# A recommendation tower: squares on ScalarE, another load order, and ScalarE's copies in another order

### Which function is being tuned?

```python
def _cin_layer(h0, h, W):                     # W: (F0 * Fi, K)
    Wr = W.reshape(h0.shape[1], h.shape[1], W.shape[1])
    return jnp.einsum('bid,bjd,ijk->bkd', h0, h, Wr)
e = jnp.stack([tbl_0[ids[:, 0]], ..., tbl_38[ids[:, 38]]], axis=1)   # (2048, 39, 32) float32
conv1 = _cin_layer(e, e, W1)                  # W1: (39 * 39, 128)
conv2 = _cin_layer(e, conv1[:, :64, :], W2)   # W2: (39 * 64, 128)
z = jnp.sum(jnp.concatenate([conv1[:, 64:, :], conv2], axis=1), axis=2)
h = jnp.concatenate([z, dense_ctx], axis=1)   # (2048, 192 + 16)
h = jnp.maximum(h @ W_top1 + b_top1, 0.0)     # 512
h = jnp.maximum(h @ W_top2 + b_top2, 0.0)     # 256
y = h @ W_top3                                # (2048, 1)
```

### What was edited?

The square of array 0 (39 rows), VectorE's second instruction in chunk `REST`, becomes an activation of ScalarE with a semaphore of its own. Arrays are loaded in the order 0, 3, 1, 2 instead of 1, 2, 0, 3 in every quarter. In quarters 1 and 2 ScalarE's order is as before, with the square added behind the factor of array 0; in quarters 0 and 3 the Gram's first copy now stands ahead of that factor. VectorE's transposition of the hidden layer stands behind chunk 4 instead of 2 in quarter 2, and the sum of z1 behind chunk 6 of quarter 2.

```diff
-LOAD_ORDER = (1, 2, 0, 3)
+LOAD_ORDER = (0, 3, 1, 2)
-HIDDEN_TURN_AT = 2
+HIDDEN_TURN_AT = (2, 2, 4, 2)
+Z1_SUM_AT = (2, 6)
...
+                if into == 0:
+                    dve.wait_ge(squared, n + 1)
                 if c == REST:
                     nc.vector.tensor_tensor(bufs[into][0:FIELDS, :], factor[0:FIELDS, :],
-                                            bufs[1][SHIFTED:SHIFTED + FIELDS, :], ALU.mult)
-                    nc.vector.tensor_tensor(bufs[into][SHIFTED:SHIFTED + FIELDS, :], factor[0:FIELDS, :],
-                                            bufs[0][0:FIELDS, :], ALU.mult).then_inc(products, 1)
+                                            bufs[1][SHIFTED:SHIFTED + FIELDS, :], ALU.mult).then_inc(products, 1)
...
+            def square(n):
+                if n >= TOTAL:
+                    return
+                if n >= SETS:
+                    act.wait_ge(summed, CHUNKS * (n - SETS) + REST + 1)
+                bufs = pairs[n % SETS]
+                nc.scalar.activation(bufs[PRODUCTS[REST][2]][SHIFTED:SHIFTED + FIELDS, :], bufs[0][0:FIELDS, :],
+                                     ACT.Square).then_inc(squared, 1)
...
+                if q == 0:
+                    hold(ahead, 2)
+                    spread_x(t, 0, (0, 1))
+                    take_gram(n - 1, 0)
+                    hold(ahead + 1, 0)
+                    square(ahead + 1)
+                    take_gram(n - 1, 1)
+                    hold(ahead + 1, 1)
+                    spread_x(t, 0, (2, 3))
+                elif q == 1:
+                    hold(ahead, 2)
+                    if t:
+                        take_z(t - 1)
+                    hold(ahead + 1, 0)
+                    square(ahead + 1)
+                    take_gram(n - 1, 0)
+                    hold(ahead + 1, 1)
+                    take_gram(n - 1, 1)
+                elif q == 2:
...
+                    hold(ahead + 1, 0)
+                    square(ahead + 1)
+                    take_gram(n - 1, 0)
+                    hold(ahead + 1, 1)
+                    take_gram(n - 1, 1)
+                    spread_x(t, 1, (2, 3))
+                else:
+                    hold(ahead, 2)
...
+                    take_gram(n - 1, 0)
+                    hold(ahead + 1, 0)
+                    square(ahead + 1)
+                    hold(ahead + 1, 1)
+                    take_gram(n - 1, 1)
...
             def sum_products(n, c):
                 pe.wait_ge(products, CHUNKS * n + c + 1)
+                if c == REST:
+                    pe.wait_ge(squared, n + 1)
```

More of the change, by code:

```diff
@@ L183, in dlrm_tower @@
         held = sem("factor_held")
+        squared = sem("squares_ready")
         products = sem("products_ready")
@@ L329, in _ @@
                 turned = n - 1 - LEAD
[L330 to L337, removed]
-                    turn_hidden(turned)
-                if n - LEAD > QUARTERS and (n - LEAD) % QUARTERS == 1:
-                    sum_z1((n - LEAD) // QUARTERS - 1)
+                if n == TOTAL:
+                    turn_hidden(turned)
+                    break
+                if q == 0:
+                    turn_x(t)
+                for c in range(CHUNKS):
+                    multiply(n, c)
+                    if c == HIDDEN_TURN_AT[q] and turned >= 0:
+                        turn_hidden(turned)
+                    if (q, c) == Z1_SUM_AT and t:
+                        sum_z1(t - 1)
             turn_hidden(TOTAL - 1)
@@ L379, in take_gram @@
             def take_gram(n, s):
+                if n < 0:
+                    return
                 act.wait_ge(aux_ready, AUX["gram", n, s])
@@ L430, in _ @@
                     hold(n, m)
+                square(n)
             hold(LEAD, 0)
+            square(LEAD)
             hold(LEAD, 1)
@@ L435, in _ @@
                 ahead = n + LEAD
-                if ahead < TOTAL:
+                if q == 0:
                     hold(ahead, 2)
[L438 to L447, removed]
-                    hold(ahead + 1, 0)
-                if n:
+                    spread_x(t, 0, (0, 1))
+                    take_gram(n - 1, 0)
+                    hold(ahead + 1, 0)
+                    square(ahead + 1)
[8 more added lines that the diff above has]
+                    square(ahead + 1)
                     take_gram(n - 1, 0)
-                if ahead + 1 < TOTAL:
                     hold(ahead + 1, 1)
-                if n:
                     take_gram(n - 1, 1)
-                if q % 2 == 0:
-                    spread_x(t, q // 2, (2, 3))
+                elif q == 2:
+                    hold(ahead, 2)
+                    spread_x(t, 1, (0, 1))
+                    if t and t % PAIR == 0:
+                        take_top1(t - 1)
+                    hold(ahead + 1, 0)
[6 more added lines that the diff above has]
+                    hold(ahead, 2)
+                    if t and t % PAIR == 0:
+                        take_top2(t - 1)
+                        take_y(t - 1)
+                    take_gram(n - 1, 0)
[3 more added lines that the diff above has]
+                    take_gram(n - 1, 1)
             for s in range(GRAM_STEPS):
```

### What does the profiler show before the change?

How to read it: one execution, slowest core, us unless ns; L and a number is a source line. 1 busy time by engine, 2 the same in 40 slices (tenths; PEclk the granted TensorE clock), 3 DMA queues, 4 the chain that set the end, 5 groups by cost and what they waited for, 6 DMA issues and landing times. The chain is left out here.

```text
span 912.4 us, 25539 instructions
## 1 busy us (share of the span) xinstructions
PE 756.7 (83%) x10784; PEld 511.4 (56%) x10784; DVE 684.8 (75%) x614; ACT 548.3 (60%) x938; POOL 589.4 (65%) x628
## 2 busy tenths in 40 slices
PE   0006279888998999999997999999988999799977
PEld 0002146546675667566674766566755767476756
DVE  2017489596879889898889887978879878988820
ACT  0002177574767677776766676757767676767651
POOL 6777777777777777777777777777777777200000
PEclk9998579999999999999999999999999999999988
DMA  5257586878788877886888778897888788865300
GB/s 160 42 112 173 130 209 155 209 166 186 172 199 195 203 174 195 207 208 166 192 194 200 182 169 194 196 200 173 193 214 190 167 192 201 205 163 158 99 1 1
DMA packets 146790, 153.89 MB, mean 169 GB/s; under 512 B 105138, under 2 KB 116004, under 8 KB 146292
## 3 DMA queue, kind: packets, MB, share of 16 engines
q1 hardware_dynamic: 126436, 141.86, 62.1%
q0 software_dynamic: 19968, 10.26, 9.0%
q10 hardware_dynamic: 272, 0.14, 0.1%
HBM read 141.94 MB, written 15.47 MB: 173 GB/s over the span
## 5 line engine op out<-in xcount | busy, mean ns | idle before, releaser
L265 POOL DMA_INDIRECT x_rows<-in_tbl,ids_sb x624 | 589.2, 944 | 192.5 <-issue 189.9
L305 DVE TENSOR_TENSOR array<-held_ps,array 117x1024 f32<-117x1024 f32 x256 | 300.8, 1214 | 21.9 <-ACT held_ps L347 15.4
L347 ACT ACTIVATE held_ps<-array 117x1024 f32<-117x1024 f32 x192 | 195.8, 1020 | 176.7 <-DMA array<-x_fields 110.1
L480 PE MATMUL hidden_ps<-pairs,w_pair 117*32 117x256 f32 (+1 forms) x3072 | 207.7, 402 | 71.5 <-DVE pairs L305 68.5
L480 PE MATMUL hidden_ps<-array,w_pair 117*32 117x256 f32 x4096 | 258.2, 394 | 0.0
L305 DVE TENSOR_TENSOR pairs<-held_ps,array 117x1024 f32<-117x1024 f32 x128 | 153.8, 1202 | 115.0 <-DMA array<-x_fields 86.3
L498 PE MATMUL aux_ps<-x_diag,hx 64*128 64x80 f32 x2048 | 147.9, 285 | 76.7 <-ACT gram_x L347 44.2
L498 PEld LDWEIGHTS aux_ps<-x_diag,hx 64*128 64x128 f32 x2048 | 128.1, 192 | 131.6 <-ACT gram_x L347 58.5
L480 PEld LDWEIGHTS hidden_ps<-array,w_pair 117*32 117x32 f32 x4096 | 129.3, 114 | 94.5 <-issue 18.5
L480 PEld LDWEIGHTS hidden_ps<-pairs,w_pair 117*32 117x32 f32 (+1 forms) x3072 | 96.0, 114 | 139.2 <-issue 77.3
L347 ACT ACTIVATE gram_h<-aux_ps 64x320 f32<-64x320 f32 x256 | 110.1, 430 | 71.1 <-PE aux_ps L498 62.4
(11 more groups left out here) (23 smaller groups left out, 170.7 us busy)
## 6 DMA issues: line engine op xcount, KB each, us to landing
array<-x_fields SPq DMA_DIRECT2D x768, 156.0 KB
x_rows<-in_tbl,ids_sb POOLq DMA_INDIRECT x624
x_fields<-x_rows SPq DMA_DIRECT2D x64, 80.0 KB
x_fields<-x_fields SPq DMA_DIRECT2D x16, 320.0 KB
x_fields<-x_rows SPq DMA_DIRECT2D x64, 76.0 KB
w_second<-in_w_pairs SPq DMA_DIRECT2D x1, 1280.0 KB
w_final<-in_w_final SPq DMA_DIRECT2D x1, 640.0 KB
wt<-in_w_top SPq DMA_DIRECT2D x1, 512.0 KB
```

The lines of the kernel that those rows point to most:

```text
L265: pool.indirect_dma_start(out=x_rows[p][:, f * DIM:(f + 1) * DIM], out_offset=None, in_=tables[f], in_offset=bass.IndirectOffsetOnAxis(ap= ...
L305: nc.vector.tensor_tensor(bufs[into][0:rows, :], factor[0:rows, :], bufs[sbuf_m][0:rows, :], ALU.mult).then_inc(products, 1)
L347: return nc.scalar.activation(out, in_, ACT.Copy)
L480: last = nc.tensor.matmul(hidden_ps[n % 2][KTILE * g:KTILE * (g + 1), h * half:(h + 1) * half], w_pair[0:rows, c, h * KTILE:(h + 1) * KTIL ...
```

### How fast was the old version?

| | before |
|---|---|
| time, median of 3 runs | 919.76 us (912.03 to 920.18) |
| time of the profiled execution | 914.56 us |
| its span | 912.4 us |
| busy: PE, PEld | 756.7 us (83%), 511.4 us (56%) |
| busy: DVE | 684.8 us (75%) |
| busy: ACT | 548.3 us (60%) |
| busy: POOL | 589.4 us (65%) |
| data moved | 153.89 MB, mean 169 GB/s |

### What was predicted before the run?

The gather, 48.9 us a tile and ending near 782 us, was taken as the bound; 16 us more put the last transposition near 798 instead of 821, saving 23 of 919.8 us: about 897 us, range 880 to 914.

### Did it help?

The kernel now needs 1.1% less time.

| | before | after |
|---|---|---|
| time, median of 4 runs | 919.95 us (912.03 to 920.18) | 906.6 us (905.21 to 906.97) |
| ratio to before | | 0.9886, 95% interval 0.9843 to 0.993 |
| profiled execution, its span | 914.56 us, 912.4 us | 906.93 us, 904.8 us |
| busy: DVE | 684.8 us | 609.6 us |
| busy: ACT | 548.3 us | 615.5 us |

Faster by 1.1% by the ratio (the medians lie 13.35 us, 1.5%, apart), where 2.5% was forecast. The profile of before shows one of its quicker executions, so the two traces differ by only 7.6 us. Medians are of all runs; ratios leave out those that a disturbance made over 1.5% longer than the kernel's fastest. The waits of a kernel are those of one execution.

What follows compares the result with a forecast made beforehand.

Steps and rivals of the forecast that it cites:

- the load order: VectorE's waits for loaded arrays: loading arrays 0 and 3 first should remove most of 25.5 us (400 us of the middle).
- the gather is the floor: GpSimd's gathers never wait for the rest; products can drop to 48.9 us a tile, but not below.
- the end after the gather, estimated at 16 us: Last tile: a load and a quarter's products put the last transposition near 798 instead of 821 us, saving 23 us.
- the pace to be won, read as 51.2 against 48.9 us a tile: VectorE's transposition of x, once a tile, lags the gather, about 39 us behind at the last tile.
- what the squares are worth: Second 39-row product leaves VectorE: 1.22 us a quarter, 77.9 us in all; ScalarE gets some 65 us.
- the path that was named as the way to a slower time: ScalarE's squares delay Gram copies, TensorE's waits double (about 30 us more), VectorE waits for factors: about 940 us; slower, 0.09.

Runs made afterwards that it cites:

- short gathers: Kernel before with 29 of 39 fields gathered, the other 10 fields of x held constant: 884.45 us, ratio 0.9637; the same edit in the changed kernel: 851.04 us, ratio 0.9264.

### Why was the prediction right in its direction and wrong in its size?

**The main cause.** The kernel became 1.1% faster (ratio 0.9886; medians 919.95 and 906.6 us) by its new orders of loads and copies, and not by moving the squares. The load order alone, put on the kernel before, gave 906.53 us (ratio 0.9862, 0.9767 to 0.9958), within its interval as much as the whole change. The move that looked largest, the squares from VectorE to ScalarE, gave nothing that can be seen: with them put back the changed kernel took 908.56 us (0.9889), and alone they cost 1.35% (929.19 us, 1.0135). It did not become faster by more because the gather is a floor and the steps behind the last gather take 28.6 us, not the 16 us of the forecast.

What the load order does is plainest at the first tile. Arrays 0 and 3, which the first product takes, now come first, and the first product of its fourth quarter starts at 113.6 us instead of 117.9 (113.8 with the load order alone). So 4.4 of the 9.9 us between the two traces were won by the second tile's transposition, and 5.5 over the 14 tiles behind it. No single wait carries the 5.5 in the changed kernel: VectorE's waits for arrays and factors even rose from 88.8 to 140.3 us (130 to 780 us) while its work fell by 54.8. The parts do not add up: without the new load order the changed kernel still had 0.9886. That each of these sets runs into the gather's pace would explain it, but is not shown: in the traced executions, of these two the longest of each, x was transposed every 49.4 us without the new load order and every 49.6 with the squares put back, against 49.1 in the changed kernel and 49.5 before.

**Right: the gather is the floor.** The prediction held that GpSimd gathers without a pause and that the products can't go faster than its 48.9 us a tile. After the change VectorE transposes x every (811.17 - 123.54) / 14 = 49.1 us from the second tile on, and the chain that ended last runs 65% through the gathers and 21% through their issue. With 29 of 39 fields gathered the changed kernel fell to 851.04 us and the kernel before to 884.45. So 33 us of difference lie in the changes of the other engines, and the full gather lets 13 of them through.

**Wrong: the end after the gather, estimated at 16 us.** This is the step that failed. The forecast put the last transposition of x 16 us (a load and a quarter's products) behind the end of the gather at 782, at 798 us, 23 us sooner than before. It came at 811.2, 28.6 us behind the last gather's issue at 782.5. Two steps had been put at nothing: 3.5 us until the gather has landed, and 6.0 us in which the store of x holds the loading queue. The load and the products were longer than said, 19.1 us: 6.9 until the loaded array is copied, 2.1 until the first product starts, and 10.1 of products. So 9.9 us were won instead of 23, and 2.3 of them were lost behind it; the medians differ by more than the traces, 13.35 us against 7.6, as the traced execution of the kernel before was a quick one. Whether the store ahead of the load is needed stays open: with all stores behind the loads the kernel took 930.63 us (ratio 1.0087), and in its trace the store then waited behind loads that waited for TensorE.

**Wrong: the pace to be won, read as 51.2 against 48.9 us a tile.** The 51.2 were the mean over all tiles with the first, whose successor starts 74.8 us later: its third and fourth quarters are loaded, at 82.5 and 105.9 us, only behind the stores of the second tile, which wait for that tile's gather. With the stores issued behind all four loads this first gap was 52.5 us. From the second tile on the kernel before already kept (821.06 - 127.92) / 14 = 49.5 us, 0.6 above the gather; with short gathers it did 48.5. So it lost only 9 us to the gather over 14 tiles, of which 5.5 were won.

**Wrong: what the squares are worth.** VectorE's 77.9 us of squares were taken as the main saving, as VectorE was said to be in series with every quarter. With 75.2 us of work taken off it the kernel was no faster than with the squares put back. The squares alone on ScalarE raised VectorE's waits for ScalarE's factors from 34.3 to 112.3 us (130 to 780 us) and TensorE's wait for Gram copies from 27.1 to 50.4. So the path that was named as the way to a slower time is real; with the new orders the Gram copies were waited for 27.5 us, as before. That the time fell although the saving named first was not there is luck in part: the load order, named beside it, was worth enough.

**Half right: the load order.** Loading arrays 0 and 3 first was to remove most of VectorE's 25.5 us of waits for arrays (350 to 750 us). In the changed kernel they rose to 34.1. Products that keep up with the gather would have to wait for what it delivers; no run tests this. With the load order alone they fell from 54.5 to 41.2 us (130 to 780 us), and the longest from 9.1 to 5.2.

The Trainium skill, "Perfetto Trace Analysis", section "Identifying the Most-Contended Engine", tells to take the occupancy of VectorE, ScalarE and GpSimd (for TensorE the share of its weight loads, here 56%) and to improve the highest first. By that VectorE (75%) comes ahead of GpSimd (65%). The trace does not agree here: GpSimd's idle time was issue in 189.9 of 192.5 us, so at 65% it was hardly ever free, and taking 75 us off VectorE gave nothing that can be seen.

The Trainium skill, "Perfetto Trace Analysis", section "Tensor Engine Instruction (MATMUL, LD_WEIGHTS)", says that ScalarE and VectorE take their instructions strictly first in, first out. The squares alone agree with it: 67.6 us of them, put in ScalarE's order, raised the waits for what stood behind them by 78.0 us for factors and 23.3 for Gram copies.

### What carries over to other kernels?

Before counting what an engine is spared, find the stream that never waits for anybody (here a gather with nothing but issue between its instructions), and compare its pace with that of the rest from the second tile on, with the start left out: the difference is all that any change elsewhere can win in the steady part. Look at the start by itself: here 4.4 of 9.9 us were won there. For the end, write down every step from the last item of that stream to the last work, queue order included, before calling it small. When a change has several parts, expect them not to add up under such a floor, and suspect the part that moves work onto an engine that others wait for.

### What was not expected of the hardware?

- An indirect transfer of 128 rows takes GpSimd 0.945 us and 0.30 us of issue: 624 of them filled 782 us in the kernel before and after alike, and nothing in the page's busy share (65%) tells that it is the limit. Only in the two slowest kernels with all fields did GpSimd also wait for VectorE, 7.3 us (the squares alone) and 6.2 us (the stores behind the loads).
- A third of the partitions does not make an instruction shorter: VectorE's product of 39 x 1024 elements takes 1.216 us and that of 117 x 1024 takes 1.214. ScalarE's square of 39 x 1024 takes 1.048 us and its copy of 117 x 1024 takes 1.022 (function and destination differ too); 64 squares cost it 67.1 us, against 77.9 us on VectorE.
